# Four-block graph network on one core: staging ahead of keeping in the last pass, and a PSUM copy of the weights in the second attention pass

## The diff under test

In the last pass ACT's order becomes stage(i+2), load_mask(i+2), keep(i), store(i-2). In the second attention pass ACT writes the 56 exponentials of a window a second time, to the start of pd in PSUM, ahead of the ones in SBUF, and DVE's scaling of three tiles reads that copy. ACT's own scaling and the factor go on reading SBUF.

```diff
+        weights_ps = pd[:, 0:WH]
...
                     v.tensor_tensor(flow[b][:, 0:DT * BW].rearrange("p (t h c) -> p t h c", h=H2, c=HD + 1)[:, :, :, 0:HD],
                                     ring2[:, bass.ds(start, DT * BW)].rearrange("p (t c) -> p t c", c=BW)[:, :, 0:D]
                                     .rearrange("p t (h c) -> p t h c", c=HD),
-                                    weights[:, bass.ds(k, DT * H2)].rearrange("p (t h) -> p t h", h=H2).unsqueeze(3)
+                                    weights_ps[:, bass.ds(k, DT * H2)].rearrange("p (t h) -> p t h", h=H2).unsqueeze(3)
                                     .broadcast_to([P, DT, H2, HD]), ALU.mult).then_inc(row_scaled.sem, 1)
...
                 def exps(w):
                     after(act, window_scored, w + 1)
                     after(act, window_factor, w)
+                    nc.scalar.activation(weights_ps, leaky[:, WH:2 * WH], ACT.Exp)
                     nc.scalar.activation(weights, leaky[:, WH:ZW], ACT.Exp).then_inc(window_weights.sem, 1)
...
                     if inside(i) and inside(i + 2):
+                        stage_group(i + 2, b, start, need)
                         load_mask(i + 2, b, need)
                     if inside(i):
                         keep_back(i, b)
                     if inside(i - 2):
                         store(i - 2, j)
-                    if inside(i) and inside(i + 2):
-                        stage_group(i + 2, b, start, need)
```

## What the kernel has to compute

```python
# third block: graph attention with two heads of 64
e = leaky_relu(a_src[src] + a_dst[dst], 0.2)
ee = exp(e - segment_max(e, dst)[dst])
msg = xs[src] * (ee / segment_sum(ee, dst)[dst])[:, :, None]
x = x + prelu(segment_sum(msg, dst) + bias)
# fourth block: one of four products per edge, chosen by its type; maximum per destination
msg = (x_src @ weight[r] + bias[r]) where rel == r
x = x + h @ weight[-1] + bias[-1] + segment_max(msg, dst)
```

## The kernel as it stood

| what | value |
|---|---|
| median of three runs | 5934.4 us |
| the profiled execution's own time | 5929.27 us |
| its span in the profile | 5927.5 us |
| busy: PE | 3654.2 us (62%) |
| busy: DVE | 3238.8 us (55%) |
| busy: ACT | 1958.6 us (33%) |
| busy: POOL | 3864.0 us (65%) |
| mean granted clock of PE, share of full speed | 0.775 |
| second attention pass, first to last gather start | 3620.5 to 4611.0 us |
| last pass, first to last gather start | 4770.4 to 5825.7 us |

### Its profile

How to read it: one execution, slowest core, us unless ns; L and a number is a source line. 1 busy time by engine, 2 the same in 40 slices (tenths; PEclk the granted TensorE clock), 3 DMA queues, 4 the chain that set the end, 5 groups by cost and what they waited for, 6 DMA issues and landing times. The chain is left out here.

```text
span 5927.5 us, 98732 instructions
## 1 busy us (share of the span) xinstructions
PE 3654.2 (62%) x18635; PEld 3174.2 (54%) x18636; DVE 3238.8 (55%) x8215; ACT 1958.6 (33%) x6380; POOL 3864.0 (65%) x4036
## 2 busy tenths in 40 slices
PE   3445455544565535889999783445555656666766
PEld 3444455444555524677777543334455446666666
DVE  4233444434455655788888833345555734555555
ACT  2111111111122204666676652233444422222222
POOL 4777777677777667777774007777777067777651
PEclk8667787766677757999999985666667877777777
DMA  4222222211111123344443302222222233333331
GB/s 122 61 62 63 64 65 66 71 52 53 53 53 53 47 48 90 111 115 116 120 115 100 115 6 51 53 54 53 53 53 53 65 105 91 95 96 96 88 83 53
DMA packets 347572, 439.10 MB, mean 74 GB/s; under 512 B 129315, under 2 KB 243823, under 8 KB 347360
## 3 DMA queue, kind: packets, MB, share of 16 engines
q0 software_dynamic: 129056, 262.08, 17.0%
q1 hardware_dynamic: 148596, 117.11, 6.3%
q10 hardware_dynamic: 69819, 58.90, 3.3%
HBM read 324.58 MB, written 113.18 MB: 74 GB/s over the span
## 5 line engine op out<-in xcount | busy, mean ns | idle before, releaser
L1000 PE MATMUL pa<-arena,weighted 128*128 x4480 | 863.8, 368 | 853.1 <-POOLq L719 497.7
L1000 PEld LDWEIGHTS pa<-arena,weighted 128*128 128x128 f32 x4480 | 798.7, 274 | 906.6 <-issue 906.3
L2709 POOL DMA_INDIRECT arena<-y_tab,y_idx x784 | 741.1, 945 | 471.1 <-issue 223.4
L1405 POOL DMA_INDIRECT arena<-t_tab,src_idx x784 | 778.7, 993 | 266.5 <-issue 217.8
L725 POOL DMA_INDIRECT arena<-h_tab,src_idx x784 | 742.8, 947 | 307.1 <-issue 222.8
L2288 POOL DMA_INDIRECT arena<-t_tab,src_idx x784 | 752.9, 960 | 245.0 <-issue 222.8
L725 POOL DMA_INDIRECT arena<-sage_tab,src_idx x784 | 740.0, 944 | 261.9 <-issue 213.6
L2854 PE MATMUL pd<-arena,weighted 128*128 128x128 f32 x2240 | 445.5, 381 | 2.0 <-ACT arena L2886 2.0
L2529 PE MATMUL pa<-weighted 128*128 128x130 f32 x2240 | 427.8, 368 | 18.8 <-ACT weighted L2607 8.2
L2854 PEld LDWEIGHTS pd<-arena,weighted 128*128 128x128 f32 x2240 | 432.1, 295 | 2.5 <-ACT arena L2886 2.5
L2529 PEld LDWEIGHTS pa<-weighted 128*128 128x128 f32 x2240 | 398.4, 275 | 31.7 <-issue 16.1
(11 more groups left out here) (553 smaller groups left out, 7238.1 us busy)
## 6 DMA issues: line engine op xcount, KB each, us to landing
gat_tab<-out_rows SPq DMA_DIRECT2D x244, 260.0 KB
mask<-cut_row ACTq DMA_DIRECT2D x160, 224.0 KB
arena<-t_tab,src_idx POOLq DMA_INDIRECT x1568
arena<-h_tab,src_idx POOLq DMA_INDIRECT x784
arena<-sage_tab,src_idx POOLq DMA_INDIRECT x784
y_tab<-arena SPq DMA_DIRECT2D x49, 256.0 KB, 2.3
arena<-y_tab,y_idx POOLq DMA_INDIRECT x784
arena<-gat_tab SPq DMA_DIRECT2D x12, 1040.0 KB, 5.0
```

What stands on the lines that cost most here:

```text
L1000: ins = nc.tensor.matmul(pa[:, b * CE:b * CE + RW], hot[b][:, t * P:(t + 1) * P], ring[:, bass.ds(start + t * RW, RW)], start=(t == 0), st ...
L1405: nc.gpsimd.indirect_dma_start(out=rows[:, g % QR * QT + t, :], out_offset=None, in_=t1_tab[:, :], in_offset=bass.IndirectOffsetOnAxis(ap= ...
L2709: nc.gpsimd.indirect_dma_start(out=edge_rows[:, g % RG * GT + t, 0:D], out_offset=None, in_=y_tab[:, :], in_offset=bass.IndirectOffsetOnAx ...
```

## A guess before measuring

The prediction took POOL's gathers to bound the last pass once stage and turn left its loop. From 5934.4 us it took 150 for the last pass and added 6 for the second exponential: 5790 us, range 5757 to 5850.

## Measured

Faster: a run takes 2.7% less time than it did.

The changed kernel takes 5774.85 us (median of four runs, 5773.3 to 5776.77) beside 5934.99 us for the kernel before (median of four runs, 5929.08 to 5937.46): the ratio is 0.9732 with a 95% interval of 0.9715 to 0.9749, about 160 us less. The profiled execution has a span of 5771.4 us where it was 5927.5.

The account below looks back on a forecast made before the run.

Parts of the forecast that it names:

- The loop: Last pass: keep, the stage behind it and PE's turn follow one another in a loop of 6.96 us a step.
- The gathers as the next bound: Last pass: without 79.8 us of ring waits the last gather ends near 5747; the end comes 150 us earlier.
- The pace of the freed loop: Last pass: stage and turn, some 1.7 us, leave the loop, and its pace falls to about 5.3 us.
- The second attention pass: There the second exponential costs 0.25 us in some 25 windows, 6 us more; weights in PSUM gain nothing measurable.
- The sum: Whole kernel: 5934.4 - 150 + 6 = 5790 us.
- The rival: Last pass: stage awaiting an unlanded group delays ready keep, 0.94 us in 112 groups, about 6045 us; slower: chance 0.04.

## Afterwards

### Why the prediction was right, and which steps missed

The main cause of the 160 us is the new order of ScalarE's work in the last pass. It took the copy of the next group and its transposes out of the loop that set the pace, until the indirect gathers set it: with the order alone the kernel took 5778.22 us beside 5928.94, a ratio of 0.9741 where both parts together have 0.9732. The forecast was 5790 us, with a range of 5757 to 5850.

*The loop.* The forecast said that a step of 6.96 us held the copy of kept rows, the copy of the next group and TensorE's transposes of it one behind the other. That held: with three sevenths of the last pass's gathers left out the old order still took 1123.1 us there (1157.1 with all of them), GpSimd then waiting 483.0 us for its ring. It was a little too strict: in the kernel before 39.5 us of waiting for landed groups lay in this pass too.

*The gathers as the next bound.* The forecast took the 79.8 us of ring waits off GpSimd's run, put the end of the last gather at 5747 us and allowed 30 us behind it. The last gather ended at 5751.1 us, without any ring wait, and the end came 20.3 us later. The pass became 153 us shorter where 150 were forecast. Two errors partly cancel in this: from the first to the last the gathers took 983.5 us where the forecast left 976.5, and what follows took 10 us less than was allowed. Most of the first error is that each of the 19 ring waits holds the 0.30 us that lie between any two gathers, 5.7 us in all by this estimate, and these stayed. That gathers, and not TensorE, end it now is shown by leaving three sevenths of them out: the changed kernel's last pass fell from 1003.8 to 660.0 us.

*The pace of the freed loop* was the mis-sized term: 5.3 us were forecast, and with enough rows at hand it is 3.83 us. The estimate took the copy and the transposes off the old step and left the other matmuls as they were. They don't stay so. In one step of the kernel before the copy of kept rows ended at 5406.83 us and the next one began at 5412.88; between them lie TensorE's select and its transposes back:

```profile
5408.65 3.20 PE L2854 MATMUL pd<-arena,weighted 128*128 128x128 f32 x14
...
5411.65 1.12 PE L2846 MATMUL pc<-ident,weighted 128*128 128x128 f32 x7
```

From the end of the one copy to the start of the select it was 1.82 us; in the changed kernel with three sevenths of the gathers left out it is 0.24 us. That is 1.58 us for the copy and the transposes, near the forecast of 1.7. From the start of the select to the next copy it was 4.23 us and is 2.68, and these 1.55 us were missed. In the kernel before, TensorE stood idle for about 2 us in each step and had a mean granted clock of 0.77 to 0.78 of full speed, a mix of its two levels of 1.2 and 2.4 GHz; its selects of 14 matmuls took 1.73 to 1.83 us wholly at the higher level, 3.2 us wholly at the lower, and 2.9 us in the median where the level changed. In the freed loop the clock was 1.00 and a select took 1.8 us. This cost the forecast little, since gathers hide the pace; it would have missed far had they been shorter: with three sevenths of them left out the last pass took 660.0 us, and 160 steps of 5.3 us are 848.

*The second attention pass* was the step with the wrong sign. The forecast had the second exponential cost 0.25 us in some 25 windows, 6 us in all, and no gain from the weights' new place. Measured were 6 us the other way: 1143.2 to 1144.2 us from this pass's first gather to the next pass's in three kernels with PSUM weights, 1147.6 to 1151.2 in three without, and 0.9989 (0.9980 to 0.9999) of the time with this part alone. Two things were overlooked. The exponential hides: from a window's first exponential to ScalarE's next copy it is 1.25 us in the median of the 40 windows in both kernels (4625.55 to 4626.80 us in a late window before, 4622.82 to 4624.07 after). And the gain isn't VectorE's, whose 160 scalings went from 541 to 536 ns, 0.8 us in all, but GpSimd's: of the 59 gathers longer than 0.96 us in the kernel before, 58 overlapped a scaling with both inputs in SBUF, for 8.0 us in all; with one input in PSUM two were left. GpSimd waited less than 1 us for its ring there, so the time comes off its run of gathers: from the first to the last they took 989.3 to 993.3 us in the three kernels with SBUF weights and 983.4 to 984.7 us in the three with PSUM weights.

In the Trainium skill, the page "SBUF — State Buffer", section "Who interferes with whom", says that "a DVE instruction with two SBUF inputs contends with a GpSimd instruction that reads SBUF". The trace agrees for the indirect gathers, whose row numbers lie in SBUF: 59 of 748 were stretched, and two of 750 once one input lay in PSUM. The same section calls such a contention "an exclusive lock". The trace agrees: all 53 gathers that began under a scaling with 0.15 us or more to go lost what was left of it, less about 0.12 us, and the scaling kept its 0.53 to 0.55 us. The section also infers that making a GpSimd DMA's descriptors is spared by a tensor_tensor. The trace doesn't tell a gather's reading of row numbers from its making of descriptors; it shows that none of the 121 gathers that were 0.1 us or more under way when a scaling began was stretched.

*The sum.* 5934.4 - 153 - 6 is 5775 us, and 5774.85 was measured. So close a match is partly luck: the two profiled executions, from which the 153 and the 6 are read, differ by 156 us, as what lies ahead of both passes grew by 2.9, while the medians differ by 160, and the kernel before alone spread from 5929.08 to 5937.46 us. Of the 15 us between forecast and result, 12 are the sign of the second attention pass and 3 the last pass. The rival, that a stage waiting at the head would hold a ready keep back and make the kernel slower, is to be seen in the trace (stages waited 451.2 us for groups, scans 317.8 us for masks), but the work it delays had to wait for the gathers anyway.

### What to carry to other kernels

When a copy leaves a loop, ask at once which engine is next to bind and read its own time without its waits: here the run of GpSimd's gathers, less 79.8 us of waiting for the ring, gave the new run to within 7 us of 983. A freed loop's pace should not be computed from matmul times taken at a mixed clock. And an operand's place can matter to another engine than the one that reads it: where gathers of GpSimd set the pace, look for longer gathers that begin while VectorE reads two inputs from SBUF.

### What the runs showed of the hardware

An indirect gather of GpSimd, 0.944 us as a rule, took 0.97 to 1.16 us when it began while VectorE multiplied two SBUF operands and had 0.15 us or more to go (all 53 of the kernel before, 38 of 38 with the new order alone, 54 of 54 in the kernel before with three sevenths of the last pass's gathers left out). It lost what was left of VectorE's instruction, less 0.12 to 0.13 us. Three that began up to 0.09 us ahead of it took 1.41 to 1.45 us. Those that were 0.1 us or more under way when it began kept their length, 121 of 121 in the kernel before. VectorE's own instruction kept 0.53 to 0.55 us. With one operand in PSUM both kept their times: none of the 31, 37 and 37 gathers of the three kernels with PSUM weights that began so was longer than 0.96 us.

TensorE's granted clock in the last pass was 0.77 to 0.78 of full speed where each step held an idle stretch of 2 us, 0.78, 0.82 and 0.90 in three successive stretches of the changed kernel (to 5100, to 5400 and to the end), and 1.00 in the changed kernel's loop with three sevenths of the gathers left out, where TensorE was busy for 85 to 87% of the time. The changed kernel's rows by stretch (from:to and length in us, busy us and instructions of PE, PEld, DVE, ACT and POOL, then the granted clock, DMA share, GB/s) show it:

```profile
4815.00:5100.00 285.00, 186.28 (x1117) 175.06 (x1118) 148.71 (x203) 70.22 (x79) 215.47 (x228) 0.78 0.33 94
5100.00:5400.00 300.00, 205.98 (x1356) 192.77 (x1354) 179.28 (x243) 86.47 (x96) 226.85 (x240) 0.82 0.35 100
5400.00:5771.40 371.40, 269.98 (x1995) 249.23 (x1995) 257.73 (x354) 128.20 (x142) 265.57 (x281) 0.90 0.39 106
```
